# Loading the query and key weights of a hybrid transformer layer in one transfer, and storing the output by channel chunk

### What is the reference?

```python
def _L0_attn_a_ref(x, w_qkv, w_proj, b_proj):
    qkv = jnp.einsum('bse,he->bsh', x, w_qkv)
    q, k, v = jnp.split(qkv, 3, axis=-1)
    scores = jnp.einsum('bqh,bkh->bqk', q, k) * scale
    probs = jax.nn.softmax(scores, axis=-1)
    out = jnp.einsum('bqk,bkh->bqh', probs, v)
    ...

x = x + _L0_attn_a_ref(_layernorm(x, axis=-1), ...)
x = x + _L0_ffn_ref(_layernorm(x, axis=-1), ...)
x = x + _L0_attn_b_ref(_layernorm(x, axis=-1), ...)
x = x + _L0_ffn_ref(_layernorm(x, axis=-1), ...)
```

### What was edited?

The eight pieces of the query and key weights go in one transfer into the first eight slots of AR (4 MB as written), issued before the first wave and waited for by its first matmul alone; the matmuls of all three waves read them there. The slots are marked as read by every wave, so that G and V wait for it, and as written by the load, which waits for the down projection of the sequence before. The store of y is split into eight transfers, one per channel chunk, each of which waits for that chunk alone.

```diff
+            wqld = dma(sch, "gpsimd",
+                       lambda e: e.dma_start(
+                           out=bass.AP(AR, 0, [[24 * S, 128], [2048, CH], [1, 2048]]),
+                           in_=d_wqk.rearrange("c w p e -> p c w e")),
+                       wkeys=[("ar", s_) for s_ in range(8)])
+
             def emit_mwave(wave):
                 bank_w = {gi: sch.wqw(("ps", gi)) for gi in range(len(wave))}
                 for oc in range(CH):
-                    slot = 2 * (oc % 2)
-                    dm = dma(sch, "gpsimd",
-                             (lambda _oc=oc, _sl=slot: (lambda e: e.dma_start(
-                                 out=WB[:, 1024 * _sl:1024 * _sl + 2048],
-                                 in_=d_wqk[_oc].rearrange("w p e -> p w e"))))(),
-                             wkeys=[("wb", slot), ("wb", slot + 1)])
                     mk = None
                     for gi, (ec, eh) in enumerate(wave):
                         mk = sch.op("tensor",
...
-                                         bank(_b), wbs(_sl, 128 * _ec, 128),
-                                         wbs(_sl + 1, 512 * _eh, 512),
+                                         bank(_b),
+                                         ar(2048 * _oc + 128 * _ec, 128),
+                                         ar(2048 * _oc + 1024 + 512 * _eh, 512),
                                          start=_st, stop=_sp)))(),
-                                    waits=(([dm] if gi == 0 else []) +
+                                    waits=(([wqld] if gi == 0 and oc == 0 else []) +
                                            (bank_w[gi] if oc == 0 else [])),
                                     inc=("t" if gi == len(wave) - 1 else None))
-                    sch.read(("wb", slot), mk)
-                    sch.read(("wb", slot + 1), mk)
                 for gi, (ec, eh) in enumerate(wave):
-                    sch.wrote(("ps", gi), ("t", sch.cnt["t"]))
+                    mkk = ("t", sch.cnt["t"])
+                    sch.wrote(("ps", gi), mkk)
+                    for s_ in range(8):
+                        sch.read(("ar", s_), mkk)
...
-            yw = []
             for c in range(CH):
-                yw += sch.rqw(("xfc", c))
-            yst = dma(sch, "sync",
-                      (lambda _s=s_i: (lambda e: e.dma_start(
-                          out=d_y[_s].rearrange("c p t -> p c t"),
-                          in_=bass.AP(XF, 0, [[CH * S, 128], [S, CH], [1, S]]))))(),
-                      waits=yw)
-            for c in range(CH):
+                yst = dma(sch, "sync",
+                          (lambda _s=s_i, _c=c: (lambda e: e.dma_start(
+                              out=d_y[_s][_c], in_=xf(_c, 0, S))))(),
+                          waits=sch.rqw(("xfc", c)))
                 sch.read(("xfc", c), yst)
```

More of the change, by code:

```diff
@@ L325, in emit_mwave @@
                         mk = sch.op("tensor",
-                                    (lambda _sl=slot, _ec=ec, _eh=eh, _b=gi,
+                                    (lambda _oc=oc, _ec=ec, _eh=eh, _b=gi,
                                      _st=(oc == 0), _sp=(oc == CH - 1):
                                      (lambda e: e.matmul(
-                                         bank(_b), wbs(_sl, 128 * _ec, 128),
-                                         wbs(_sl + 1, 512 * _eh, 512),
+                                         bank(_b),
+                                         ar(2048 * _oc + 128 * _ec, 128),
+                                         ar(2048 * _oc + 1024 + 512 * _eh, 512),
                                          start=_st, stop=_sp)))(),
-                                    waits=(([dm] if gi == 0 else []) +
+                                    waits=(([wqld] if gi == 0 and oc == 0 else []) +
                                            (bank_w[gi] if oc == 0 else [])),
                                     inc=("t" if gi == len(wave) - 1 else None))
-                    sch.read(("wb", slot), mk)
-                    sch.read(("wb", slot + 1), mk)
                 for gi, (ec, eh) in enumerate(wave):
-                    sch.wrote(("ps", gi), ("t", sch.cnt["t"]))
+                    mkk = ("t", sch.cnt["t"])
+                    sch.wrote(("ps", gi), mkk)
+                    for s_ in range(8):
+                        sch.read(("ar", s_), mkk)
                     ev(sch, "vector",
```

### What does the profiler show before the change?

One profiled execution on the slowest core, in us unless ns is written; L12 is line 12 of the kernel. 1 busy time (PEld: TensorE's weight loads), 2 busy tenths in 40 slices (PEclk: granted clock), 3 DMA queues, 4 the chain that ended last, 5 costly groups with the idle time before them and its releaser, 6 DMA issues.

```text
span 5177.0 us, 50431 instructions; the slowest of 8 cores (5161.7 to 5177.0 us)
## 1 busy us (share of the span) xinstructions
PE 4141.5 (80%) x18368; PEld 1747.9 (34%) x18368; DVE 1157.8 (22%) x1625; ACT 1002.1 (19%) x1520; POOL 216.7 (4%) x387
## 2 busy tenths in 40 slices
PE   3699968999675665999836999689996755669997
PEld 1233323444332231344302333234443322314443
DVE  1300032111224433211112000321112244332211
ACT  0232122110322222210002312221103222221100
POOL 0000000000000000000000000000000000000000
PEclk7699978999886776999966999799997867769999
DMA  6300012222600000222373000122225000002223
GB/s 134 53 1 8 10 17 30 41 35 35 98 1 0 1 3 7 37 37 37 57 174 49 1 13 4 17 33 37 37 39 92 1 1 1 3 6 37 41 33 94
DMA packets 78378, 175.31 MB, mean 34 GB/s; under 512 B 6336, under 2 KB 6464, under 8 KB 74048
## 3 DMA queue, kind: packets, MB, share of 16 engines
q0 software_dynamic: 73840, 138.50, 17.5%
q1 hardware_dynamic: 4304, 33.58, 2.0%
HBM read 293.76 MB, written 16.78 MB: 60 GB/s over the span
## 4 chain that ended last, share of the span: by engine, by line
PE 77%; DVE 10%; ACT 4%; DMA 4%; issue 3%; DVEq 0%; ACTq 0%; POOL 0%; POOLq 0%; SPq 0%
PE PS L94 53%; PE PS L648 13%; PE PS L486 5%; DVE PS L812 4%; DMA WB<-wqk 3%; PE PS L527 2%; PE PS L257 2%; ACT SQ L251 2%; DVE XN L224 2%; DVE XN L277 1%; PE PS L328 1%; DMA y<-XF 1%; DMA XF<-x 1%; DVE WB L828 1%; DVE WB L819 1%
## 5 line engine op out<-in xcount | busy, mean ns | idle before, releaser
L94 PE MATMUL PS<-XN,WB 128*128 128x512 bf16 x6144 | 1363.8, 386 | 65.1 <-DVE XN L277 62.3
L94 PEld LDWEIGHTS PS<-XN,WB 128*128 128x128 bf16 x6144 | 607.7, 99 | 821.5 <-issue 122.1
L94 PE MATMUL PS<-XN,AR 128*128 128x512 bf16 x3072 | 709.1, 396 | 42.0 <-DVE XN L277 31.5
L648 PE MATMUL PS<-AR,WB 128*128 128x512 bf16 x3072 | 663.7, 379 | 4.5 <-DVE AR L597 4.5
L597 DVE SCALAR_TENSOR_TENSOR AR<-PS,SQ 128x512 bf16<-128x512 f32 x384 | 265.6, 692 | 1118.8 <-PE PS L94 1071.2
L94 PE MATMUL PS<-AR,XN 128*128 128x512 bf16 x2048 | 475.9, 385 | 2.1 <-ACT AR L436 1.8
L94 PEld LDWEIGHTS PS<-XN,AR 128*128 128x128 bf16 x3072 | 309.8, 101 | 439.3 <-issue 105.9
L591 ACT ACTIVATE SQ<-PS 128x512 bf16<-128x512 f32 x384 | 229.3, 597 | 1046.7 <-PE PS L94 1046.5
L648 PEld LDWEIGHTS PS<-AR,WB 128*128 128x128 bf16 x3072 | 300.3, 98 | 367.9 <-issue 6.3
L94 PEld LDWEIGHTS PS<-AR,XN 128*128 128x128 bf16 x2048 | 191.9, 99 | 251.1 <-issue 45.5
L486 PE MATMUL PS<-AR 128*128 128x512 bf16 x1024 | 245.1, 384 | 19.3 <-DVE MISC L497 15.3
(11 more groups left out here) (60 smaller groups left out, 1738.9 us busy)
## 6 DMA issues: line engine op xcount, KB each, us to landing
WB<-wqk POOLq DMA_DIRECT2D x48, 512.0 KB, 6.8
WB<-wg POOLq DMA_DIRECT2D x96, 256.0 KB, 3.6
WB<-wu POOLq DMA_DIRECT2D x96, 256.0 KB, 4.6
WB<-wdc POOLq DMA_DIRECT2D x96, 256.0 KB, 4.7
AR<-wb POOLq DMA_DIRECT2D x12, 2048.0 KB, 44.4
XF<-x SPq DMA_DIRECT2D x2, 8192.0 KB, 41.9
y<-XF SPq DMA_DIRECT2D x2, 8192.0 KB, 32.8
WB<-wpc POOLq DMA_DIRECT2D x32, 256.0 KB, 3.5
```

The source lines that it names most:

```text
L94: (lambda e: e.matmul(_o, _l, _r, start=_st, stop=_sp)))(),
L648: (lambda e: e.matmul(bank(_b), wbs(_sl, 128 * (_c % 8), 128), ar(S * _c + TT * _g, TT), start=(_c == 0), stop=(_c == HHC - 1))))(),
```

### How fast was the old version?

| | before |
|---|---|
| time, median of 2 runs | 5179.21 us (5179.15 to 5179.27) |
| the profiled execution's own time | 5178.59 us |
| its span on the slowest core (all cores 5161.7 to 5177.0) | 5177.0 us |
| TensorE busy with matmuls | 4141.5 us, 80% |
| VectorE, ScalarE busy | 1157.8 us, 22%; 1002.1 us, 19% |
| matmuls of M (L328), busy; idle before them, ended by the weights | 110.9 us; 171.6 us |
| transfers of these weights | 48, median 6.8 us to landing |
| x load, y store | 2 each, median 41.9 and 32.8 us to landing |
| granted TensorE clock, mean of a core | 0.860 to 0.864 |

### Did it help?

New time over old: 0.9811, so faster.

The kernel after is faster: against the kernel before, the ratio is 0.9811 (95% interval 0.9783 to 0.9839). That a gain is there is clear; whether it is over 2%, as forecast with a chance of 0.80, the interval does not settle. Four of the five compared runs took 5068.4 to 5070.0 us, the fifth 5110.7 us; before took 5177.84 us, median of 10. By those four, about 109 us went (2.1%), where the sum of the forecast had 131 us (5050 us, range 5028 to 5085 us).

The account below looks back on a forecast made before the run. The prediction took TensorE as bound by DMA where the change acts; 2 + 50 + 43 + 16 + 20 = 131 us saved gave 5048 us, and it predicted 5050 us, range 5028 to 5085 us.

Parts of the forecast that it names:

- the sum of the forecast: Whole kernel: 2 + 50 + 43 + 16 + 20 = 131 us saved, so 5048 us.
- the granted clock reaches the higher level: TensorE in M's later waves: 9 matmuls at the low clock, the rest at 0.22 us each.
- The forecast for the four later waves: M's second and third waves no longer wait for weights: 27 + 23 us saved in the first sequence, 20 + 23 us in the second.
- The forecast's way to under 2%: Clock stays low in all six waves of M, 0.455 us per matmul: gives back about 47 us, 5095 us; within 2%, chance 0.18.
- The split store: End of the kernel: only an eighth of the 24 us store of y stays exposed, 20 us saved.
- the gain around wave 0: M's first wave waits for the whole load: about even in the first sequence (2 us in the sum), 16 us saved in the second.

### Why was the prediction right, and which term was off?

**The main cause of the measured gain** is the one load of the query and key weights: alone, with the store of y left whole, the kernel took 5102.7 us, where the kernel before took 5174.7 to 5178.5 us beside it in four of five runs. It acts in two ways, and both were forecast. M, the product of the query and key weights, is made in three waves of matmuls per sequence, and the two later ones no longer wait for pieces of weights that are read again: with the wait of wave 0, the first of them, counted in, TensorE's idle time in front of the matmuls of M fell from 170.9 to 120.3 us on core 3. And since it then works without a break, the granted clock reaches the higher level inside each wave: the same 256 matmuls were busy for 68.9 us instead of 109.3 us. The forecast for the four later waves of both sequences was 93 us; on core 3 they shrank by 93.1 us (34.7 to 13.5, 34.6 to 9.2, 34.2 to 11.9 and 32.9 to 8.7 us). That the sum is so close is in part luck: the forecast read another core, had 27 us for the first of them and 20 us for the third, and core 3 gave 21 and 22 us. The forecast's way to under 2%, a clock that stays low at a cost of 47 us, did not come true: in the second wave it was 0.50 for the first 4 us and 0.90 over the rest. The gain came down to about 2% by another term.

**The split store** was forecast to leave an eighth of a 24 us store at the end: 20 us saved. On core 3 that end went from 22.3 to 3.9 us, 18.4 us saved. The split alone made a kernel of 5140 us, some 37 us less than before, since the x load of the second sequence starts earlier too.

**The term that was too large is the gain around wave 0**, which has to wait for the whole load of the weights, in both sequences. The step read: weights 26.5 us, x 24 us, "sharing the queues, both end about 50 us after their start". They did not. The weights landed 56.3 and 60.2 us after their issue, and x after 42.8 to 44.4 us. What failed is the size of the two terms, not that they add up: the weights with no x beside them needed 29.9 to 34.0 us, since the rate that the forecast took, 158 GB/s as written, was that of another load, of six transfers of 2 MB behind each other, and 4.2 MB in 29.9 us is 140 GB/s. And x alone needed 27.3 to 28.0 us, since its rate had been taken from the store of y, 350 GB/s; 8.4 MB in 28.0 us is 300 GB/s. The sums, 57.9 and 60.8 us, are what the kernel waits. In the first sequence the layer norm behind wave 0 therefore started 6 us later than before instead of 2 us earlier, and in the second it gained 7 us (79.1 instead of 86.4 us after the last matmul of the first sequence) instead of 16 us: 17 of the 22 us by which the forecast of 131 us missed the 109 us.

**The rest**, about 5 us, is less than 2 us of the last store and 3 us or so in the stretches behind M, and the runs do not settle the latter. On core 3 the lead over the kernel before held at about 40 us from the end of M in the first sequence to the start of its last down projection, and fell to 37.3 us in it, beside the stores of y, with 1.8 us of TensorE's waits for that projection's weights. But the other three cores of that die lost only 0.1 to 0.5 us there, and with the split store alone core 3 lost nothing there, so the stores are a possible cause on single cores and not shown as a general one.

**What was not seen in the forecast**: the large load, with the V weights behind it, also slows what it runs beside. With the store left whole, the store and the x load took 46.5 and 44.7 us, where they had taken 42.4 and 40.6 us, and the one load was worth 74 us and not the 87 to 95 us that were expected of it before that run. The Trainium skill (DMA: Bandwidth & Descriptors, Issuing engines are not separate DMA queues) says that transfers started by different engines run on the same DMA engines and interleave; the traces agree, with an x load of 28 us alone and of 43 us beside the V weights.

### What carries over to other kernels?

When small operands are read again in pieces and TensorE waits for each piece, loading them once can pay twice, as here: the waits go, and the unbroken run brings the clock up; count both. When a change gathers many small gates into one, work out the gate from transfers of the same kind and direction, each alone, and add them: here two loads in flight together ended at the sum, so the one that is needed first is better issued alone, with the others held behind it by a wait. All of the others have to be held: with x alone held behind the weights the kernel took 5066.1 us, and with the V weights held too 5037.3 us, against the 5068.4 us of the kernel after.

### What did the runs show of the hardware?

A transfer on the same queue behind another takes next to nothing from it (the first matmul moved from 58.72 to 58.28 us when the 2 MB behind were held), but a transfer on another queue slows it: x took 28 us alone, 43 us beside the V weights, and 43 us beside the query and key weights. The pair of x and the query and key weights loses nothing by it: 56.3 us together, 57.9 us one after the other.

A load of 8.4 MB was slower than a store of the same size on the same queue: over all eight cores 27.0 to 30.8 us against 22.3 to 25.2 us, each with nothing beside it on its core. The load that casts float32 to bfloat16 comes nearer to the plain load's 300 GB/s when it is counted by what it reads: 8.4 MB in 29.9 us is 281 GB/s, where the 4.2 MB that it writes are 140 GB/s. The two loads also stand on different queues, so the runs do not show that the bytes read are the reason.
